# The last expert stage of a four-layer model on its 1,280 chosen rows, instead of on all 4,096 tokens

### What is the reference?

```python
probs = jax.nn.softmax(logits, axis=-1)
g, eidx = jax.lax.top_k(probs, TOP_K)                    # TOP_K = 2, E = 8
fg = g.reshape(t * TOP_K)
fe = eidx.reshape(t * TOP_K)
masked = jnp.where(fe[None, :] == jnp.arange(E)[:, None], fg[None, :], -jnp.inf)
vals, idx = jax.lax.top_k(masked, CAP)                   # CAP = 160
gates = jnp.where(jnp.isfinite(vals), vals, 0.0)
tok = tok_of[idx]
h = jax.nn.relu(jnp.einsum('ecd,edf->ecf', xf[tok], w1)) # 128 -> 256
ye = jnp.einsum('ecf,efd->ecd', h, w2) * gates[..., None]
y = jnp.zeros_like(xf).at[tok.reshape(-1)].add(ye.reshape(-1, d))
```

### Which lines change?

`capacity_stage` no longer makes or returns the kept weights, and in layer 3 it now gives each kept token two digits of its place in the expert's list. A new `few_dispatch_stage` makes the lists (8 x 160 token numbers) from one-hot products, with the one-hot tiles made for four token tiles at a time, writes the table of rows, and clears two totals in DRAM. A new `few_experts_stage` gathers 8 tiles of 128 rows and 2 tiles that hold the last 32 rows of four experts each, runs each expert on 160 columns, and adds the weighed rows into the two totals in turn. A new `few_collect_stage` loads both totals and turns them, adding the pair up in PSUM.

```diff
 # capacity_stage
-            sp.wait_ge(tied, 6)
-            sp.dma_start(scratch[1].rearrange("e (c n) -> (e c) n", n=N), out[:, :]).then_inc(returned, 16)
-            sp.wait_ge(returned, 16)
-            sp.dma_start(wT[0:experts, :], scratch[1]).then_inc(returned, 16)
-            sp.wait_ge(returned, 32)
...
-            dve.tensor_tensor(out[:, :], hits[:, :], val[:, :], ALU.mult).then_inc(tied, 1)
 # program
-            capacity_stage(nc, "cap3", 8, 160, {**capacity, **weights("m3_")}, wT, scratch_rows(8))
-            experts_stage(nc, "e3", nT, wT, 8, [i // 2 for i in range(16)], 0, weights("m3_"),
-                          ACT.Relu, plus, up=False)
+            capacity_stage(nc, "cap3", 8, 160, {**capacity, **weights("m3_")}, wT, scratch_rows(8), few_digits)
+            few_dispatch_stage(nc, "disp3", nT, few_digits, weights("disp_"), wT, consts, few_table, few_lists, few_totals,
+                               slots_f, few_tokens)
+            few_experts_stage(nc, "e3", weights("m3_"), consts, few_table, few_totals, few_tokens)
+            few_collect_stage(nc, "col3", few_totals, consts, plus)
 # few_dispatch_stage: E, HI, LO, FOUR = 8, 5, 32, 4; NT = 32 tiles of 128 tokens; FIRST = 128
+        # sync
+            sp.wait_ge(sem("zeroed"), 1)
+            for total in totals:
+                for k in range(NT // 4):
+                    sp.dma_start(total.rearrange("(t p) c -> p t c", p=P)[:, 4 * k:4 * k + 4, :],
+                                 zeros[:, :, :]).then_inc(sem("totals_cleared"), 16)
+            for k in range(4):
+                sp.wait_ge(sem("row_copied"), (k + 1) * NT // 4)
+                part = slice(k * NT // 4, (k + 1) * NT // 4)
+                sp.dma_start(out[:, part, :], rows[:, part, :]).then_inc(sem("table_stored"), 16)
+            sp.wait_ge(sem("found_copied"), 1)
+            for e in range(E):
+                sp.dma_start(lists[e].rearrange("(h l) -> h l", l=LO),
+                             found[HI * e:HI * e + HI, LO * e:LO * e + LO]).then_inc(sem("lists_stored"), 16)
+            sp.wait_ge(sem("lists_stored"), 16 * E)
...             # four loads of the lists into listed, a wait for them, the table and the totals
+        # tensor
+            def turn(t):
+                if t >= 2:
+                    pe.wait_ge(sem("row_copied"), t - 1)
+                pe.transpose(h_ps[t % 2][:, 0:P], src[:, t * P:(t + 1) * P], consts["ident"][:, :])
+                pe.matmul(h_ps[t % 2][:, P:P + E], wT[:, t * P:(t + 1) * P], consts["ident"][:, 0:E],
+                          start=True, stop=True).then_inc(sem("row_turned"), 1)
+            for g in range(GROUPS):
+                for k in range(FOUR):
+                    turn(FOUR * g + k)
+                pe.wait_ge(sem("numbered_ready"), g + 1)
+                for k in range(FOUR):
+                    t = FOUR * g + k
+                    mm = pe.matmul(f_ps[:, :], is_hi[g % 2][:, k, :, :].rearrange("p e h -> p (e h)"),
+                                   numbered[g % 2][:, k, :, :].rearrange("p e l -> p (e l)"),
+                                   start=(t == 0), stop=(t == NT - 1))
+                mm.then_inc(sem("multiplied"), 1)
+        # vector, for each group of four tiles: is_hi (128x160), is_lo (128x1024), numbered (128x1024)
+                dve.tensor_tensor(is_lo[:, :, :, :], by_tile[:, 1, own, :].unsqueeze(3).to_broadcast([P, FOUR, E, LO]),
+                                  lo_digits[:, :].unsqueeze(1).unsqueeze(1).to_broadcast([P, FOUR, E, LO]),
+                                  ALU.is_equal).then_inc(sem("lo_ready"), 1)
...
 # few_experts_stage: E, NBLK, LAST = 8, 2, 32; CAP = 160; TILES = [8, 9, 0, 1, ... 7]
+        # sync
+            sp.dma_start(gate_w[:, :, :], w["gate_w"]).then_inc(sem("w_loaded"), 16)
+            sp.dma_start(down_w[:, :, :], w["down_w"]).then_inc(sem("w_loaded"), 16)
+        # gpsimd
+            for t in TILES:
+                pool.indirect_dma_start(out=rows[:, t, :], out_offset=None, in_=table[:, :],
+                                        in_offset=bass.IndirectOffsetOnAxis(ap=slot_tokens[:, t:t + 1], axis=0)
+                                        ).then_inc(gathered[t], 16)
+            for e in range(E):
+                pool.wait_ge(sem("scaled"), 2 * e + 2)
+                if e >= 2:
+                    pool.wait_ge(scattered[e % 2], 32 * (e // 2))
+                last = slice(LAST * (e % 4), LAST * (e % 4) + LAST)
+                for part, t, k in ((slice(0, P), e, e), (last, E + e // 4, E + 2 + e)):
+                    pool.indirect_dma_start(out=totals[e % 2][:, :],
+                                            out_offset=bass.IndirectOffsetOnAxis(ap=slot_tokens[0:part.stop - part.start, k:k + 1], axis=0),
+                                            in_=weighed[part, t, :], in_offset=None,
+                                            compute_op=ALU.add).then_inc(scattered[e % 2], 16)
+        # tensor
+            for e in range(E):
+                gate(e)                 # 2 matmuls of 160 columns
+                if e + 1 < E:
+                    turn(e + 3)         # a transpose of gathered rows
+                if e >= 1:
+                    down(e - 1)         # 2 + 2 matmuls, into 128 and into 32 rows
+            down(E - 1)
 # few_collect_stage
+            for c in range(NCH):
+                part = slice(PER * c, PER * (c + 1))
+                for i in range(2):
+                    sp.dma_start(sums[i][:, part, :], totals[i].rearrange("(t p) c -> p t c", p=P)[:, part, :]).then_inc(loaded[c], 16)
...
+                for t in range(PER):
+                    for i in range(2):
+                        mm = pe.matmul(t_ps[c % 2][:, t * P:(t + 1) * P], sums[i][:, PER * c + t, :], consts["ident"][:, :],
+                                       start=(i == 0), stop=(i == 1))
```

More of the change, by code:

```diff
@@ L1955, in capacity_stage @@
         rank = st.sb("rank", [P, N])
-        out = st.sb("out", [P, N])
         trial = st.sb("trial", [P, 3])
@@ L1970, in capacity_stage @@
         r_ps = st.ps("r_ps", [P, 1]) if digits is not None else None
-        names = "loaded spread counted summed stepped tied tied_summed returned placed places_summed".split()
-        loaded, spread, counted, summed, stepped, tied, tied_summed, returned, placed, places_summed = (
+        names = "loaded spread counted summed stepped tied tied_summed placed places_summed".split()
+        loaded, spread, counted, summed, stepped, tied, tied_summed, placed, places_summed = (
             st.sem(n) for n in names)
@@ L2360, in _, with few_dispatch_stage @@
             dve.wait_ge(updated, NCH)
+def few_dispatch_stage(nc, name, src, digits, w, wT, consts, table, lists, totals, slots_f, slot_tokens):
+    with ExitStack() as ctx:
+        st = Stage(nc, ctx, name)
+        E, HI, LO, FOUR = 8, 5, 32, 4
+        NT = TOK // P
+        PARTS = P // E
+        PER = TOK // PARTS // P
+        GROUPS = NT // FOUR
+        FIRST = 4 * LO
+        numbers = st.sb("numbers", [P, NT])
+        hi_digits = st.sb("hi_digits", [P, HI])
+        lo_digits = st.sb("lo_digits", [P, LO])
+        turned = st.sb("turned", [P, 2, PER, P])
+        by_tile = st.sb("by_tile", [P, 2, NT, E])
+        is_hi = [st.sb(f"is_hi{i}", [P, FOUR, E, HI]) for i in range(2)]
+        is_lo = st.sb("is_lo", [P, FOUR, E, LO])
+        numbered = [st.sb(f"numbered{i}", [P, FOUR, E, LO]) for i in range(2)]
+        rows = st.sb("rows", [P, NT, P + E])
+        found = st.sb("found", [E * HI, E * LO])
+        listed = st.sb("listed", [2 * E + 2, P])
+        zeros = st.sb("zeros", [P, 4, P])
+        d_ps = [st.ps(f"d_ps{i}", [P, PER, P]) for i in range(2)]
+        h_ps = [st.ps(f"h_ps{i}", [P, P + E]) for i in range(2)]
+        f_ps = st.ps("f_ps", [E * HI, E * LO])
+        l_ps = st.ps("l_ps", [P, 2 * E + 2])
+        names = ("loaded listed_set zeroed totals_cleared digits_turned digits_copied by_tile_ready hi_ready lo_ready numbered_ready "
+                 "multiplied row_turned row_copied table_stored found_copied lists_stored lists_loaded list_turned "
+                 "slots_copied slots_ready").split()
+        S = {n: st.sem(n) for n in names}
+        sem = lambda n: S[n]
+        block = ctx.enter_context(nc.Block())
+        @block.sync
+        def _(sp):
+            sp.dma_start(numbers[:, :], w["numbers"]).then_inc(sem("loaded"), 16)
+            sp.dma_start(hi_digits[:, :], w["hi_digits"][:, 0:HI]).then_inc(sem("loaded"), 16)
+            sp.dma_start(lo_digits[:, :], w["lo_digits"]).then_inc(sem("loaded"), 16)
+            sp.wait_ge(sem("zeroed"), 1)
[3 more added lines that the diff above has]
+                                 zeros[:, :, :]).then_inc(sem("totals_cleared"), 16)
+            out = table.rearrange("(t p) c -> p t c", p=P)
+            for k in range(4):
[7 more added lines that the diff above has]
+            sp.wait_ge(sem("lists_stored"), 16 * E)
```

(204 more changed lines are left out.)

### What does the profiler show before the change?

How to read it: one execution, slowest core, us unless ns; L and a number is a source line. 1 busy time by engine, 2 the same in 40 slices (tenths; PEclk the granted TensorE clock), 3 DMA queues, 4 the chain that set the end, 5 groups by cost and what they waited for, 6 DMA issues and landing times. The chain is left out here.

```text
span 4505.0 us, 86571 instructions
## 1 busy us (share of the span) xinstructions
PE 3536.3 (78%) x32848; PEld 1943.5 (43%) x32848; DVE 2223.9 (49%) x4752; ACT 1782.7 (40%) x3433; POOL 841.0 (19%) x836
## 2 busy tenths in 40 slices
PE   4999278749994999589999869862988855997498
PEld 2554255425552444245555434331555523554243
DVE  3665552234444333255556433352999944654333
ACT  2444112113332444334334435564777713443143
POOL 1110017411100444222122013200000002120032
PEclk7999589968996999789999979975899967998699
DMA  2221043212211000122222010025000022220100
GB/s 76 57 60 28 11 162 45 30 41 68 53 41 48 1 0 0 26 45 45 45 41 43 8 36 0 0 81 84 1 1 1 1 76 59 62 55 12 41 0 19
DMA packets 203477, 169.28 MB, mean 38 GB/s; under 512 B 93570, under 2 KB 178180, under 8 KB 198564
## 3 DMA queue, kind: packets, MB, share of 16 engines
q1 hardware_dynamic: 191860, 155.29, 14.1%
q0 software_dynamic: 11264, 8.92, 1.5%
HBM read 106.94 MB, written 52.46 MB: 35 GB/s over the span
## 5 line engine op out<-in xcount | busy, mean ns | idle before, releaser
L601 ACT ACTIVATE att_prob<-att_slot 128x768 f32<-128x768 f32 (+1 forms) x384 | 283.7, 739 | 462.8 <-PE att_slot L494 315.1
L707 DVE TENSOR_REDUCE att_neg<-att_slot 128x6 f32<-128x768 f32 (+1 forms) x384 | 330.0, 862 | 239.8 <-PE att_slot L469 146.9
L2455 PE MATMUL e_out_ps<-e_hid,e_down_w 128*128 128x512 f32 x784 | 396.4, 595 | 1.9 <-POOL e_hid L2498 1.9
L1179 DVE TENSOR_REDUCE att_neg<-att_slot 128x6 f32<-128x768 f32 x256 | 244.9, 957 | 228.1 <-PE att_slot L975 224.5
L1100 ACT ACTIVATE att_prob<-att_slot 128x768 f32<-128x768 f32 x256 | 207.4, 810 | 330.7 <-PE att_slot L989 330.7
L2479 ACT ACTIVATE e_weight<-e_wb_ps 128x512 f32<-128x512 f32 x256 | 152.7, 597 | 372.7 <-PE e_wb_ps L2440 352.4
L2443 PE MATMUL e_g_ps<-main_hT,e_gate_w 128*128 (+1 forms) x528 | 271.3, 597 | 0.0
L2498 POOL TENSOR_TENSOR e_hid<-e_act,e_weight 128x512 f32<-128x512 f32 x128 | 164.0, 1281 | 474.9 <-PE e_out_ps L2455 194.6
L2543 DVE TENSOR_TENSOR e_hid<-e_act,e_weight 128x512 f32<-128x512 f32 x128 | 88.6, 692 | 318.8 <-PE e_out_ps L2455 202.1
L2455 PEld LDWEIGHTS e_out_ps<-e_hid,e_down_w 128*128 128x128 f32 x784 | 146.1, 189 | 197.3 <-issue 159.2
L2498 POOL TENSOR_TENSOR e_hid<-e_mid,e_weight 128x512 f32<-128x512 f32 x128 | 162.3, 1268 | 282.1 <-PE e_out_ps L2455 136.6
(11 more groups left out here) (443 smaller groups left out, 7378.2 us busy)
## 6 DMA issues: line engine op xcount, KB each, us to landing
stack_rows<-att_parts SPq DMA_DIRECT2D x192, 96.0 KB, 2.3
att_qst<-stack_rows SPq DMA_DIRECT2D x96, 96.0 KB
att_kst<-stack_rows SPq DMA_DIRECT2D x96, 96.0 KB
att_qst<-stack_rows SPq DMA_DIRECT2D x96, 64.0 KB
att_kst<-stack_rows SPq DMA_DIRECT2D x96, 64.0 KB
e_gate_w<-in_m_gate_w SPq DMA_DIRECT2D x6, 1024.0 KB, 5.1
e_down_w<-in_m_down_w SPq DMA_DIRECT2D x6, 1024.0 KB, 9.8
diff_q<-att_parts SPq DMA_DIRECT2D x64, 96.0 KB, 2.1
```

Source lines behind the costliest of these rows:

```text
L601: act.activation(prob[(k // 2) % 2][:, 2 * (k % 2):2 * (k % 2) + 2, :], x[:, :, 0:SW], ACT.Exp, scale=SCALE).then_inc(sem("exped"), 1)
L707: dve.tensor_reduce(neg[:, 2 * k:2 * k + 2, :], x, AX.X, ALU.max, negate=True).then_inc(sem("maxed"), 1)
L1179: dve.tensor_reduce(neg[:, :, k, :], x, AX.X, ALU.max, negate=True).then_inc(sem("maxed"), 1)
L2455: pe.matmul(out_ps[:, :], down_w[:, i, :], hid[i % RING][:, :], start=(i == 0 and not bias), stop=(i == NB - 1)).then_inc(sem("down_done"), 1)
```

### How fast was the old version?

| what | value |
|---|---|
| time, median of 3 runs | 4504.83 us (4496.37 to 4507.5) |
| the profiled execution | 4506.87 us, span 4505.0 us |
| TensorE (PE) busy | 3536.3 us, 78% of the span |
| VectorE (DVE) busy | 2223.9 us, 49% |
| ScalarE (ACT) busy | 1782.7 us, 40% |
| GpSimd (POOL) busy | 841.0 us, 19% |
| layer 3: capacity stage | 4170.6 to 4226 us |
| layer 3: expert stage | 4226 to 4489 us |
| layer 3: final addition and store | 4489.7 us to the end |

### Faster or slower?

Change in run time: -3.5%.

The changed kernel takes 4346.41 us (median of 4 runs, 4343.63 to 4348.43) against 4504.82 us for the kernel before on the same chip: 158.4 us less, a ratio of 0.9651 with a 95% interval of 0.9634 to 0.9668. The forecast was 4376 us with 4352 us as the low end, so the kernel is faster than the whole range. The profiled execution took 4346.16 us, span 4344.2 us.

A forecast was written before the change was run, and what follows sets the result against it. The prediction took TensorE to bound the old expert stage of 263 us. Dispatch 55, experts 48 and collecting 30 us make 133 us, 130 us less: 4375 us, given as 4376 us, range 4352 to 4402 us.

The forecast's parts named there:

- The main cause: Old expert stage, 4226 to 4489 us: TensorE bounds it, busy 239.2 of 263 us, as all tokens pass all hidden blocks.
- The expert stage: New expert stage: GpSimd paces with ten gathers and sixteen scatters, TensorE's matmuls fit underneath; 48 us.
- gathers and first wait: New expert stage: ten gathers at 0.94 us with 0.30 us between, 12.4 us, and some 3 us of first wait.
- the sixteen scatters: New expert stage: sixteen scatters at 1.56 us with 0.30 us between take 30 us; those of 32 rows may cost less.
- the last landing: End of the new expert stage: 3 us for the last scatter to land.
- The dispatch: List-making stage: 8 us of start, a loop of 34 us and a tail like layer 0's 12 us; 55 us.
- some 4.3 us: Dispatch loop, per four tiles: TensorE paces with 4 x 0.57 us of products and about 2 us of turning rows.
- The tail: End of the dispatch: like layer 0's 12 us, with fewer stores but more loads.
- Collecting: Last new stage: 30 us for two totals, from layer 0's 26 us for one, loads no longer issued one after another.
- The capacity stage: Before the dispatch: the weights' return trip goes, the ranks into digits come; about even.
- The rival: Three new stages: dispatch costs per stage, not per row, so 331 us instead of 263 us, kernel 4573 us; slower given 0.02.
- the fears: New stages: contention of cleared totals, row stores and weights may cost more; clearing 4 MB was taken to hide under the loop.

### Why was the prediction right on the side and wrong on the size?

**The main cause held.** The forecast said that TensorE bounds the old stage because every token passes every expert. Running that stage on half of its tokens (the other half got no expert output) took 119.9 us off its 263.2 us, and TensorE's busy time fell from 239.1 us in a loop of 242 us to 120.3 us. So the main cause of the 158 us is that only 1,280 chosen rows, instead of 4,096 tokens for each of 8 experts, are multiplied: 263.2 us of stage became 112.6 us of three stages.

**The expert stage was priced right.** The forecast had GpSimd's issuing of gathers and scatters set it, 48 us; it took 47.4 us. Doubling the down matmuls added 1.8 us to it, leaving out the eight scatters of 32 rows took away 11.8 us. That the number came so near is in part luck, as two errors offset each other: gathers and first wait took 15.6 us (forecast 15.4), the sixteen scatters 27.8 us (forecast 30), the last landing 4.0 us (forecast 3). The forecast took all sixteen at the price of 128 rows, 1.86 us with the gap; the short ones cost 1.63 us. The Trainium skill, page "DMA: Bandwidth & Descriptors", section "SWDGE vs HWDGE vs iDMA", says that for a DMA issued from GpSimd a core computes the descriptors in software; the trace agrees in that GpSimd is held for each issue, 1.33 us for 32 rows and 1.55 us for 128, though it does not show what fills that time.

**The dispatch was priced 13 us too high, and this is the largest part of the miss.** The forecast added a start of 8 us, a loop of 34 us and a tail of 12 us, which is 54 us, and wrote 55 us; measured were 6.8 + 26.9 + 8.4 = 42.1 us. The step that failed most is the price of a group of four token tiles in the loop, "some 4.3 us": it was 3.35 us, which is 7 us over eight groups. Which engine paces it was right: VectorE needs 2.8 us per group and waits for TensorE. Products were priced at 0.57 us, half of the pair that layer 0's loop makes per tile, and took 0.48 us; turning the rows of four tiles was priced at 2 us and took 1.5 us. Layer 0's products have stationary tiles of 128 columns, here they have 40: the median weight load fell from 190 to 117 ns, while each matmul of 256 columns stayed at a median of 379 ns. That the shorter loads are why a product is cheaper fits these rows; no run isolates it. The tail was taken over whole from layer 0's 12 us, though 8 lists are stored instead of 16: those issues took 2.6 us, where layer 0's took 7.3 us (kernel before):

```profile
616.61 7.27 SPq L2103 DMA_DIRECT2D expert_lists<-disp_found  x16
```

**Collecting was priced 7 us too high.** The forecast put 30 us as an estimate from layer 0's 26 us for one total; measured were 23.1 us for two. Layer 0 loads piece by piece, each load waiting for the one before, so its loads stretch over 19.3 us, and TensorE waits 1.4 to 1.7 us for each further piece and works 1.1 us on it (kernel before):

```profile
919.00 19.34 SPq L2340 DMA_DIRECT2D col_sums<-expert_total  x8
```

The sixteen loads without those waits were issued in 12.6 us. TensorE began 4.9 us into the stage and then set its length, 16.5 us for 8 chunks without a stop. With one total in place of two the stage took 14.3 us.

**The capacity stage was called even, and layer 0's part of the same edit was missed.** The return trip of the kept weights has gone from a function that two layers use: 2.7 us in layer 3 and 1.9 us in layer 0. That is 4.6 us that the sum did not have.

**The sum.** 12.9 us (dispatch), 0.6 us (experts), 6.9 us (collecting) and 4.6 us (capacity) are 25 us of the 30 us between the forecast of 4376 us and the measured 4346 us; the 5 us left are less than unchanged code moves between runs. All four errors had one sign, so they added up, and the range of 26 us or less to either side was missed by 6 us on its low side.

**The rival and the fears did not come.** The way to slower was that the new stages last as long as layer 0's, a cost per stage instead of per row, 331 us; they took 112.6 us. Contention from clearing the totals was feared; with half of the clearing the dispatch took 42.2 us, no less. Of two choices in the new code one is worth little and one much: with one total in place of two the stages took about 5 us more in the trace (13.6 us more for the scatters' waits, 8.8 us less collecting), and with the one-hot tiles made one token tile at a time the dispatch took 65.9 us in place of 42.1 us.

**The clock was not in the sum at all, and it decided what grouping is worth.** With one tile at a time the granted clock stayed at 0.50, the 1.2 GHz level, through the whole loop of 52 us, each 256-column matmul at 642 ns; in groups of four it rose to 1.00, the 2.4 GHz level, at about 4226 us, when the first eight product matmuls, one behind another from 4222.96 to 4226.38 us, were nearly done, and each then took 379 ns. One more product per tile, read by nobody, brought the clock of the one-tile loop to 1.00, from 4228 us on in its trace, and its tile from 1.64 to 1.47 us. The Trainium skill, page "TensorE: Matmul & The Clock Gate", section "What's actually happening", says that "the default state is throttled, and activity releases the throttle"; the runs agree in that added work brought 0.50 to 1.00, but the loop that stayed at 0.50 was recorded busy 15.00 of 15.00 us, and no run here says why it stayed.

### What carries over to other kernels?

Where a stage's time is TensorE columns over rows that a router has thrown away, gathering the kept rows can pay even with lists, clearing and collecting around it, as it did here with 1,280 of 32,768 rows kept. The new expert stage should then be priced by how many indirect DMAs GpSimd must issue. When a relative of the new code is in the trace, take its rows apart before carrying its price over: the width of the weights, the number of DMAs, and which waits the new code has dropped. Errors of terms that all come from one relative may all point one way, and the range should allow for it. A shared function that an edit touches should be priced at every place that calls it.

### What was not expected of the hardware?

- An adding scatter of 32 rows held GpSimd for 1.33 us and one of 128 rows for 1.55 us: a quarter of the rows saves only 14%.
- TensorE stayed at the 1.2 GHz level for 52 us in a loop where its records show it busy 15.00 of 15.00 us; with one more product of 256 columns per tile it went to 2.4 GHz and the tile became shorter.
- Waiting for the adds of the expert before to land put a gap of 2.2 us before each expert's scatters in place of 0.30 us, so that an expert took some 5.4 us in place of 3.5 us.
- Sixteen writes of 256 KB each to DRAM were issued in 13.4 us, beside TensorE and VectorE at work in the same loop, at 283 to 285 GB/s with the DMA share at 0.99 to 1.01, and cleared 4 MB; with eight of them the stage took as long, 42.2 us against 42.1 us.
